# Distances laid out by position, probabilities scaled by per-row scalars on GpSimd, and new orders of work, in a vision-transformer layer on eight cores

### What is the reference?

```python
h = tok_ref(x)                                   # patches @ W + b, class token, position table
# attention, 8 heads of 96, on y = layernorm(h)
emb_sum = rel_emb[..., 0].sum(axis=-1)           # 8 heads x 199 distances
idx = clip(pos[None, :] - pos[:, None], -99, 99) + 99
attn = softmax(q @ k.T * 96 ** -0.5 + emb_sum[:, idx])
h = h + (attn @ v) @ w_o
# gated attention, 12 heads of 64, on y = layernorm(h)
q, k = layernorm(q, ...), layernorm(k, ...)      # per head
o = softmax(q * 64 ** -0.5 @ k.T) @ v
# two shared heads, and for each token the top 2 of 10 routed heads
gate = concat([w0[..., 0:1] * shared_gates, w0[..., 1:2] * routed_gates], axis=-1)
h = h + (gate[..., None] * o).reshape(B, N, 768) @ proj_w + proj_b
```

### Which lines change?

The distance table in DRAM becomes position-major: all 8 heads of a position lie side by side, with 25 skewed copies in place of 16. It is written straight from the row sums by four DMAs, with no transpose and no extension on VectorE; one DMA from DRAM to DRAM makes the other 24 copies, and four reads with rows of 296 x 8 values fill the tile. The maximum then reads one head's distances with a stride of 8 values. The gate no longer goes into the reciprocal on VectorE; GpSimd scales each of the two tiles of a head by an instruction of its own, with the reciprocal and, in `f` heads, the gate as scalars of the row. All five lists of work are new; their first lines are shown for TensorE and the DMA queue.

```diff
--- before.py
+++ after.py
@@ orders of the work (TensorE, ScalarE, VectorE, GpSimd, DMA issue) @@
 PE_WORK = """
-tok:0.0 tok:1.0 warm_up2:0.0 x1t:0.0 turn_rel:0.0 tok:2.0 tok:3.0 x1t:1.0 x1t:2.0 warm_up3:0.0 x1t:3.0 v1:0.0
-v1:0.1 v1:0.2 v1:0.3 qk1:0.0 qk1:0.1 qk1:0.2 qk1:0.3 score:a0.0 qk1:0.4 qk1:0.5 score:a0.1 qk1:0.6 qk1:0.7
-score:a0.2 score:a0.3 qk1:0.8 qk1:0.9 score:a0.4 turn_p:a0.0 qk1:0.10 score:a0.5 qk1:0.11 turn_p:a0.1 tok:4.0
-mix:a0.0 mix:a0.1 turn_p:a0.2 tok:5.0 turn_p:a0.3 score:a0.6 score:a0.7 mix:a0.2 mix:a0.3 score:a1.0 turn_p:a0.4
...
+tok:0.0 tok:1.0 warm_up2:0.0 x1t:0.0 tok:2.0 tok:3.0 x1t:1.0 x1t:2.0 warm_up3:0.0 x1t:3.0 v1:0.0 v1:0.1 v1:0.2
+v1:0.3 qk1:0.0 qk1:0.1 qk1:0.2 qk1:0.3 score:a0.0 qk1:0.4 qk1:0.5 score:a0.1 qk1:0.6 qk1:0.7 score:a0.2
+score:a0.3 qk1:0.8 qk1:0.9 score:a0.4 turn_p:a0.0 qk1:0.10 tok:4.0 turn_p:a0.1 score:a0.5 tok:5.0 qk1:0.11
+mix:a0.0 mix:a0.1 turn_p:a0.2 score:a0.6 tok:6.0 turn_p:a0.3 score:a0.7 turn_p:a0.4 mix:a0.2 mix:a0.3 v1:1.0
...
 """
...
 SP_WORK = """
-load_x:0.0 load_x:1.0 first_pos:0.0 first_tok:0.0 first_rel:0.0 first_wv:0.0 load_x:2.0 store_positions:0.0
-load_x:3.0 move_h:0.0 load_positions:3.0 load_positions:2.0 move_h:1.0 first_wq:0.0 first_wk:0.0 move_h:3.0
-write_distances:0.0 load_w2:0.0 load_positions:4.0 read_distances:0.0 load_x:4.0 load_w2:0.1 move_h:2.0
-load_x:5.0 load_wo:0.0 load_positions:5.0 load_x:6.0 load_positions:6.0 move_h:4.0 load_positions:7.0
-load_biases:0.0 move_bias:0.0 move_h:5.0 load_x:8.0 load_h:1.0 load_h:0.0 load_x:7.0 load_h:2.0 load_wp:0.0
...
+first_pos:0.0 first_tok:0.0 load_x:1.0 load_x:0.0 first_rel:0.0 first_wv:0.0 load_x:2.0 store_positions:0.0
+load_x:3.0 move_h:0.0 load_positions:2.0 load_positions:3.0 move_h:1.0 first_wq:0.0 first_wk:0.0
+write_distances:0.0 move_h:2.0 load_w2:0.0 read_distances:0.0 load_h:1.0 load_h:0.0 load_w2:0.1 load_biases:0.0
+load_x:4.0 load_positions:4.0 move_h:3.0 load_x:5.0 load_positions:5.0 load_wo:0.0 load_x:6.0 move_bias:0.0
+move_h:4.0 load_positions:6.0 load_x:8.0 load_positions:8.0 load_wp:0.0 move_v:0.0 move_h:6.0 load_h:2.0
...
 """
...
@@ -422,8 +422,8 @@
 REL_PARTS = [(0, 0, 128), (1, 0, 64), (1, 64, REL_1)]
 
 
-SKEWED = 16
-DIST_ROWS = 7 * SKEWED
+SKEWED = 25
+DIST_READS = 4
 W1_SCALE = (float(AD) ** -0.5, 1.0, 1.0)
 
 
@@ -521,7 +521,7 @@
 
 def vit_kernel(nc, x, tok_w, first_rows, pos, w_q, w_k, w_v, w_o, rel_emb, qkv_w, qkv_b, norms, proj_w, proj_b, out):
     ext_w = 2 * (SEQ - 1) + 1
-    dist_dram = nc.dram_tensor("dist_ext", (AH, SKEWED, ext_w), F32, kind="Internal").ap()
+    dist_dram = nc.dram_tensor("dist_ext", (SKEWED, 1 + ext_w, AH), F32, kind="Internal").ap()
     pos_flow = nc.dram_tensor("pos_flow", (2 * SEQ, DIM), F32, kind="Internal").ap()
     h_flow = nc.dram_tensor("h_flow", (IMAGES * SEQ, DIM), F32, kind="Internal").ap()
     v_flow = nc.dram_tensor("v_flow", (IMAGES * SEQ, VG_W), F32, kind="Internal").ap()
@@ -546,7 +546,7 @@
         wo = sb("wo", [128, CHUNKS, DIM])
         wp = sb("wp", [128, FG, DIM])
 
-        dist = sb("dist", [DIST_ROWS, AH, ROWS + SEQ])
+        dist = sb("dist", [ROWS, ROWS + SEQ, AH])
 
         posb = sb("posb", [RUN, TILES, DIM])
         bproj = sb("bproj", [RUN, DIM])
@@ -612,7 +612,6 @@
         setup_mean = h1b[2][:, 0:2 * 2 * FH].rearrange("p (n h) -> p n h", n=2)
         rel_rows = [st[:, REL_AT].rearrange("p (h d) -> p h d", h=AH) for st in (stage_a, stage_c)]
         rel_sum = h1b[3][:, 0:2 * AH].rearrange("p (n h) -> p n h", n=2)
-        ext = probt[0][0:AH, :, :].rearrange("p t k -> p (t k)")[:, 0:ext_w]
 
 
         bank_s = [ps(f"bank_s{i}", [128, 512]) for i in range(BANKS_S)]
@@ -640,8 +639,6 @@
         s_bias_row = sem("s_bias_row")
         s_affine = sem("s_affine")
         s_rel_sum = sem("s_rel_sum")
-        s_rel_t = sem("s_rel_t")
-        s_ext = sem("s_ext")
         s_ext_out = sem("s_ext_out")
         s_dist = sem("s_dist")
 
@@ -683,6 +680,7 @@
         s_v2 = sem("s_v2")
         s_glog = sem("s_glog")
         s_gexp = sem("s_gexp")
+        s_gate = sem("s_gate")
         s_ft = sem("s_ft")
         s_osb = sem("s_osb")
         s_out = [sem(f"s_out{p}") for p in range(4)]
@@ -830,16 +828,30 @@
 
             def write_distances():
 
-                sp.wait_ge(s_ext, 1)
-                sp.dma_start(dist_dram, ext[:, :].unsqueeze(1).to_broadcast([AH, SKEWED, ext_w])).then_inc(s_ext_out, 16)
+                sp.wait_ge(s_rel_sum, 2)
+                first = SEQ - 1 - (MAX_DIST - 1)
+                last = first + 2 * MAX_DIST - 1
+                for a, b, src in ((0, 1 + first, rel_sum[0:1, 0, :].unsqueeze(1).to_broadcast([1, 1 + first, AH])),
+                                  (1 + first, 1 + first + 128, rel_sum[0:128, 0, :]),
+                                  (1 + first + 128, 1 + last, rel_sum[0:REL_1, 1, :]),
+                                  (1 + last, 1 + ext_w, rel_sum[REL_1 - 1:REL_1, 1, :].unsqueeze(1)
+                                   .to_broadcast([1, ext_w - last, AH]))):
+                    dst = dist_dram[0, a:b, :]
+                    if src.shape[0] == 1:
+                        dst = dst.unsqueeze(0)
+                    sp.dma_start(dst, src).then_inc(s_ext_out, 16)
+
             def read_distances():
 
-                sp.wait_ge(s_ext_out, 16)
+                sp.wait_ge(s_ext_out, 4 * 16)
+                sp.dma_start(dist_dram[1:SKEWED, :, :],
+                             dist_dram[0:1, :, :].to_broadcast([SKEWED - 1, 1 + ext_w, AH])).then_inc(s_ext_out, 16)
+                sp.wait_ge(s_ext_out, 5 * 16)
                 for first in range(0, ROWS, SKEWED):
                     n = min(SKEWED, ROWS - first)
-                    src = bass.AP(dist_dram.tensor, SEQ - 1 - ROWS - first,
-                                  [[ext_w - 1, n], [SKEWED * ext_w, AH], [1, ROWS + SEQ]])
-                    sp.dma_start(dist[first:first + n, :, :], src).then_inc(s_dist, 16)
+                    src = bass.AP(dist_dram.tensor, (SEQ - ROWS - first) * AH,
+                                  [[ext_w * AH, n], [1, (ROWS + SEQ) * AH]])
+                    sp.dma_start(dist[first:first + n, :, :].rearrange("p j h -> p (j h)"), src).then_inc(s_dist, 16)
 
             def load_w2_rows(n):
 
@@ -956,13 +968,6 @@
                     nc.tensor.matmul(bank_s[1][:, 0:128], ident[:, 0:128], ident[:, 0:128], start=True, stop=True)
 
             warm_up(WARM_UP[0])
-
-            def turn_rel():
-
-                pe.wait_ge(s_rel_sum, 2)
-                nc.tensor.transpose(bank_s[0][0:AH, 0:128], rel_sum[:, 0, :], ident[:, 0:128]).then_inc(s_rel_t, 1)
-                nc.tensor.transpose(bank_s[1][0:AH, 0:REL_1], rel_sum[0:REL_1, 1, :],
-                                    ident[0:REL_1, 0:REL_1]).then_inc(s_rel_t, 1)
 
             def embed(bank, t):
 
@@ -1188,11 +1193,7 @@
                     project_first()
                 elif what == "keep_warm":
                     keep_warm(a)
-                elif what == "turn_rel":
-                    turn_rel()
                 else:
-                    if what == "warm_up3":
-                        pe.wait_ge(s_ext, 1)
                     warm_up(WARM_UP[int(what[-1])])
 
         @block.scalar
@@ -1371,7 +1372,6 @@
                     dve.sem_inc(s_apart, 1)
 
 
-            step(nc.vector.memset(ext[:, :], 0.0))
             step(nc.vector.memset(gexp[:, :, 4 + ROUTED:], -1.0))
             ready()
 
@@ -1388,20 +1388,6 @@
                 dve.wait_ge(s_rel, len(REL_PARTS) * 16)
                 rows = slice(0, REL_1 if n else 128)
                 nc.vector.reduce_sum(rel_sum[rows, n, :], rel_rows[n][rows, :, :], AX.X).then_inc(s_rel_sum, 1)
-
-            def extend_distances():
-
-                first = SEQ - 1 - (MAX_DIST - 1)
-                dve.wait_ge(s_rel_t, 2)
-                ready()
-                step(nc.vector.tensor_copy(ext[:, first:first + 128], bank_s[0][0:AH, 0:128]))
-                step(nc.vector.tensor_copy(ext[:, first + 128:first + 128 + REL_1], bank_s[1][0:AH, 0:REL_1]))
-                ready()
-                step(nc.vector.tensor_scalar(ext[:, 0:first], ext[:, 0:first], ext[:, first:first + 1], None, ALU.add))
-                e = first + 2 * MAX_DIST - 1
-                step(nc.vector.tensor_scalar(ext[:, e:], ext[:, e:], ext[:, e - 1:e], None, ALU.add))
-                ready()
-                nc.vector.tensor_copy(ext[:, e:e + 1], ext[:, e + 1:e + 2]).then_inc(s_ext, 1)
 
             def w1_low(n):
                 k = W1_ORDER[n]
@@ -1576,8 +1562,9 @@
                 step(nc.vector.scalar_tensor_tensor(out=gsel, in0=gcut[:, :, 0:ROUTED], scalar=-1.5,
                                                     in1=ge[:, :, 4:14], op0=ALU.is_lt, op1=ALU.mult))
 
-            def gates_scale():
-
+            def gates_scale(img):
+
+                after(dve, s_prob, scored("f", img - 1, FH - 1))
                 ready()
                 step(nc.vector.tensor_reduce(gden[:, :], gsel, AX.X, ALU.add))
```

(116 more changed lines are left out.)

345 lines of the change are left out of this document (139 added, 206 removed).

### What does the profiler show before the change?

The page is one execution under the profiler, slowest core; times in us unless marked ns, Lnnn a source line. Parts: engine busy times, 40 slices in busy tenths (PEclk is TensorE's granted clock), DMA queues, the critical chain, the costliest instruction groups (busy, mean ns, idle before and its releaser), DMA issues.

```text
span 518.2 us, 11288 instructions; the slowest of 8 cores (512.5 to 518.2 us)
## 1 busy us (share of the span) xinstructions
PE 498.3 (96%) x3491; PEld 440.4 (85%) x3491; DVE 347.5 (67%) x1193; ACT 395.8 (76%) x1320; POOL 241.9 (47%) x255
## 2 busy tenths in 40 slices
PE   4977999999999999999999999999999999999897
PEld 4956999989898998899998898889998797787676
DVE  0672688467587967655567867565589856979752
ACT  0256897668977798578977897888987896867893
POOL 6000776326345833244255825244266623865352
PEclk8899899999999999999999999999999999999999
DMA  8699232012004111220001010030000200201200
GB/s 203 165 162 244 62 88 68 2 47 87 3 1 131 43 37 56 60 93 1 9 1 56 25 63 2 1 94 8 9 33 2 91 2 9 73 9 33 72 2 27
DMA packets 15896, 28.18 MB, mean 54 GB/s; under 512 B 1920, under 2 KB 9667, under 8 KB 15644
## 3 DMA queue, kind: packets, MB, share of 16 engines
q1 hardware_dynamic: 15837, 27.46, 19.3%
HBM read 19.59 MB, written 7.85 MB: 53 GB/s over the span
## 4 chain that ended last, share of the span: by engine, by line
PE 80%; DMA 7%; DVE 5%; POOL 3%; issue 2%; SPq 1%; ACT 1%; DVEq 0%; POOLq 0%; ACTq 0%
PE bank_q L992 16%; PE bank_t L1138 10%; PE bank_c L1160 8%; PE bank_s L1127 7%; PE bank_q L1067 7%; PE bank_s L1116 7%; PE bank_c L1172 6%; PE bank_q L971 5%; PE bank_q L1086 5%; PE bank_q L1003 5%; PE bank_q L1080 4%; DMA dist<-dist_ext 2%; DMA wtok<-in_tok_w 2%; POOL prob L1758 2%; POOL ss L1752 1%
## 5 line engine op out<-in xcount | busy, mean ns | idle before, releaser
L1758 POOL TENSOR_TENSOR prob<-prob,by_row 99x394 f32<-99x394 f32 x160 | 142.6, 897 | 199.8 <-DVE by_row L1635 108.5
L1285 ACT ACTIVATE prob<-bank_s,by_row 99x197 f32<-99x197 f32 x192 | 79.8, 433 | 18.9 <-DVE by_row L1621 17.9
L1295 ACT ACTIVATE probt<-bank_t 99x396 f32<-99x396 f32 x160 | 75.8, 507 | 16.1 <-PE bank_t L1138 12.5
L1138 PEld LDWEIGHTS bank_t<-ident,prob 99*99 99x99 f32 x640 | 71.3, 166 | 10.0 <-issue 5.1
L1138 PE MATMUL bank_t<-ident,prob 99*99 99x99 f32 x640 | 78.4, 254 | 0.3 <-POOL prob L1758 0.2
L1752 POOL TENSOR_TENSOR ss<-ss,eps_pow 128x12 f32<-128x12 f32 (+2 forms) x26 | 59.0, 2272 | 25.9 <-DVE ss L1533 25.9
L1621 DVE TENSOR_REDUCE by_row<-bank_s 99x2 f32<-99x394 f32 x96 | 51.0, 562 | 25.4 <-PE bank_s L1127 25.0
L1285 ACT ACTIVATE prob<-prob,by_row 99x197 f32<-99x197 f32 x128 | 57.7, 457 | 10.9 <-DVE by_row L1613 10.6
L1613 DVE CUSTOM_DVE_ANT_0 prob<-bank_s,dist 99x197 f32<-99x197 f32 x128 | 41.1, 360 | 28.0 <-PE bank_s L1116 11.4
L1273 ACT ACTIVATE turned_qk<-bank_q,aff 128x197 f32<-128x197 f32 x96 | 44.4, 517 | 9.4 <-PE bank_q L1080 6.5
L1160 PE MATMUL bank_c<-probt,values 99*96 99x197 f32 (+1 forms) x256 | 49.6, 330 | 0.0
(11 more groups left out here) (143 smaller groups left out, 1095.1 us busy)
## 6 DMA issues: line engine op xcount, KB each, us to landing
xrun<-in_x SPq DMA_DIRECT2D x13, 384.0 KB, 3.9
v_flow<-v2s SPq DMA_DIRECT2D x10, 391.0 KB
values<-v_flow SPq DMA_DIRECT2D x8, 302.4 KB
values<-v_flow SPq DMA_DIRECT2D x8, 299.4 KB
qk<-in_qkv_w SPq DMA_DIRECT2D x1, 1159.0 KB, 14.3
posb<-pos_flow SPq DMA_DIRECT2D x10, 96.0 KB, 3.7
h_flow<-h SPq DMA_DIRECT2D x10, 96.0 KB
h0t<-h_flow SPq DMA_DIRECT2D x10, 96.0 KB
```

What stands on the lines that cost most here:

```text
L1138: ins = nc.tensor.transpose(bank_t[n % BANKS_T][0:ROWS, kt_ * COLS + r * ROWS:kt_ * COLS + (r + 1) * ROWS], prob[n % 4][:, r, TILE_AT[kt_] ...
L1285: ins = nc.scalar.activation(prob[n % 4][:, r, 0:SEQ], a, ACT.Exp, bias=negmax[n % 4][:, r:r + 1], scale=-1.0 if head.att else 1.0, accum_ ...
L1295: nc.scalar.activation(probt[n % PROBTS][:, :, :].rearrange("p a n -> p (a n)"), bank_t[n % BANKS_T][0:ROWS, 0:2 * COLS], ACT.Copy).then_i ...
L1758: nc.gpsimd.tensor_tensor(pr, pr, rec[n % 4][:, :].unsqueeze(2).to_broadcast([ROWS, TILES, SEQ]), ALU.mult).then_inc(s_prob, 1)
```

### What were the times without the change?

| | before |
|---|---|
| time, median of 3 runs (range) | 518.33 us (517.67 to 522.16) |
| profiled execution: time / span of its slowest core | 519.98 / 518.2 us |
| TensorE busy (matmul) | 498.3 us, 96% of the span |
| ScalarE busy | 395.8 us, 76% |
| VectorE busy | 347.5 us, 67% |
| GpSimd busy | 241.9 us, 47% |
| chain of waits that ended last | PE 80%; DMA 7%; DVE 5%; POOL 3% |

### Did it help?

The kernel now needs 3.7% more time.

The kernel became slower: 538.5 us (median of 4 runs, 537.79 to 541.1) against 519.76 us for the kernel before on the same chip; the ratio is 1.0373, with a 95% interval of 1.0333 to 1.0413. The forecast was 513.5 us with a range of 506 to 521. All times and ratios here are of executions in which both dies ran alike; two executions, of 591.37 and 592.95 us, in which one die was granted 0.81 to 0.85 of the clock, are left out.

What follows compares the result with a forecast made beforehand. The prediction took TensorE to be the bound in mid-kernel, with only idle time at the ends to win: 518.3 - 2.3 (wait) - 1 (other early idle) - 0.5 (load order) - 1 (tail) = 513.5 us, range 506 to 521.

Steps and rivals of the forecast that it cites:

- that GpSimd's scaling would cost about 1 us a head and hide in the middle: GpSimd, every head: two half-length instructions replace one of 897 ns, about 1 us a head expected, hidden in mid-kernel.
- bounded the head at 1.8 us and named the crowding: GpSimd: at most 2 x 897 ns a head; over 160 heads 144 us more, crowding the stages with routed heads.
- TensorE is the bound, busy all of 260 to 360 us: Mid-kernel: TensorE busy all 100 us, no work taken off it; only idle time at the two ends can be won.
- The distance tile a few us earlier, worth 2.3 + 1 us: Start: a shorter way to the distance tile saves TensorE's 2.3 us wait plus perhaps 1 us of other idle time.
- the danger if its 360 ns doubled: VectorE's maximum reading at a stride of 32 bytes: if its 360 ns doubled, 128 would add 46 us.
- The new order of the first loads may give 0.5 us: Start of the kernel: the first loads in a new order may save 0.5 us.
- About 1 us at the tail from a freer VectorE: Tail: one VectorE multiply less per head and a freer VectorE win about 1 us of TensorE's 3.6 us idle.
- The 3.6 us that the prediction set out from: Tail: TensorE's idle time after 490 us, read as 29 - 25.42 us.
- The way to the other side that was put at 532 us: Strided maximum plus GpSimd near worst case: a tenth idles TensorE, some 19 us less 5 won; slower by over 1%: 0.16.

### Why was the prediction wrong?

- **Main cause, and the step that failed: that GpSimd's scaling would cost about 1 us a head and hide in the middle.** For gated heads the 1 us was right (2 x 528 ns). For attention heads it was 2 x 868 = 1.74 us, as against 0.90 us before, and it did not hide. With the attention heads back on one tensor_tensor the changed kernel took 527.3 us in place of 538.5; with the one-operation tensor_scalar alone put into the kernel before, that took 535.0 us in place of 518.7. The cause within the cause is the form: with a second multiplication by 1.0 added, the same 128 instructions fell from 781 to 432 ns by the median and the kernel took 528.0 us.
- **Why it could not hide.** GpSimd's share of 47% was a mean. Attention heads come up to eight in a row, at places with 2.3 us inverse roots between them, and TensorE waited 7.2 us in sum for their probabilities (0.2 us before). At one place GpSimd worked 10.26 us without a gap, yet TensorE stood for only 0.38 of them; the longest wait, 1.40 us, came behind a scaling that took 2.27 us beside a long VectorE product, and in the next 4 us the granted clock was 0.62. The prediction bounded the head at 1.8 us and named the crowding, but looked for it among the routed heads and took about 1 us, near the lower end of its bound (0.9 us), as the likely case, with no row of either form to go by.
- **"TensorE is the bound, busy all of 260 to 360 us"** held as an observation (98.7 us after), yet in the prediction it was taken as slack for the others. TensorE stood 8.1 us longer over the span, and was busy 10.3 us longer with the same matmuls at a lower mean clock: 0.990 before and 0.971 after on the profiled cores. 498.3 x 0.990 / 0.971 = 508.0, close to the 508.6 us seen. On the core profiled with the attention heads back on one tensor_tensor, 0.977 went with 502.5 us, where the same ratio gives 504.9, so this is a rough account.
- **"The distance tile a few us earlier, worth 2.3 + 1 us"** had the wrong sign. The first maximum started at 50.3 us in place of 48.2. Over all cores and kernels the new loading made it later by 4.6 us in the mean. The two transposes and VectorE's extension had ended at 25.2 us, and their write went out at 27.2; without them the row sums were ready at 19.8 us, but SyncE issued the four small writes from 25.3 to 28.05 us, so the last was no earlier. Then came the third transfer (3.98 us, DRAM to DRAM). Rows eight times as long did not speed the reads: 11.70 us against 11.62 from the last issue, of the same volume. TensorE's wait of 2.3 us behind this maximum was to go; its waits behind the maxima grew to 3.3 us, the longest 2.8.
- **The strided maximum,** which the prediction named as the danger if its 360 ns doubled, rose to 520 ns. With the distances read side by side the ratio to before fell from 1.0373 to 1.0297, about 4 us; it is the second cause.
- **"The new order of the first loads may give 0.5 us"** and with it the silence on the other orders: all the new orders, put alone into the kernel before, cost 0.7% (522.0 against 518.7 us), though the first maximum started 1.8 us earlier under them.
- **"About 1 us at the tail from a freer VectorE"** did not appear: VectorE was busy 22 us less, and TensorE idled 2.9 us of the last 28.2 us of the span, as it had before (2.8). The 3.6 us that the prediction set out from held 0.8 us behind the end of the span: 490 to 519 us was read, and the span ended at 518.2.
- The way to the other side that was put at 532 us (a time slower by over 1% had a chance of 0.16) had both its parts right in kind, and in its sum GpSimd led the stride, 14.4 to 4.6 us, as it did in the runs. That its time came near is in part luck: it took 144 and 46 us of extra work, of which a tenth would be felt. Measured were 65.1 us more of scaling on GpSimd and 20 us more on VectorE, and a fifth to a third was felt: 47 us of attention scaling less gave 2.0 points (10 us), 20 us of maximum less gave 0.8 (4 us), and 50 us of scaling more in the kernel before cost 16 us.

In points of the time before: 3.7 in all, 2.0 the one-operation form, 0.6 to 0.8 the stride, 0.7 the orders. With the first two undone at once the kernel is at 1.0115 (1.0068 to 1.0162), so 0.4 beside the orders, within its uncertainty, is left for the new loading, the gated heads' form and VectorE's new wait before it overwrites the gates; these were not told apart. One trace of them is seen: near the end of all five kernels with the new form of the gated heads, TensorE waits 1.3 us for a gated head behind two inverse roots, and under the same orders with the old form it does not. The parts need not add up either: the scaling alone cost 3.2 points under the old orders and 2.0 were won back under the new. Why they differ stays open.

### What carries over to other kernels?

Time an instruction form on the engine that will run it before building a schedule on it: fewer operands or operations need not be quicker on GpSimd, and a neighbour with one more operation may be the faster. An engine at 47% in the mean can be the pace-maker of one stage; ask how many of its long instructions fall between two steps of the engine that bounds the kernel, and what the other engines run beside them. A layout that makes a one-time load neater is paid for at every use: here 128 reads at a stride of 32 bytes, for a load that was not even quicker.
